# Relation attention: both layer normalisations applied on ScalarE, with a scale and a bias per row

## The chip, the core and the metric

One core of a Trainium2 chip runs the whole program. The metric is device time in microseconds (us). TensorE (PE), VectorE (DVE), ScalarE (ACT) and GpSimd (POOL) each run their own instructions in program order and wait for one another on semaphores; SyncE (SP) issues the transfers.

## What is computed

Two decoder layers over 16 sequences of 112 rows and 256 columns, six sub-layers in all. The change is in the fourth sub-layer, the relation attention of the second layer, and in the two normalisations around it:

```python
x = _layernorm(x + _L0_ffn_ref(x, ...), axis=-1)        # its last step is done at the head of the stage
x = _layernorm(x + _L1_attn_ref(x, ...), axis=-1)       # the stage itself

def _layernorm(x, axis=-1, eps=1e-05):
    m = jnp.mean(x, axis=axis, keepdims=True)
    v = jnp.var(x, axis=axis, keepdims=True)
    return (x - m) / jnp.sqrt(v + eps)

def _L1_attn_ref(x, ...):
    q, k, v = projections of x, 16 heads of 16
    logits = li[:, :, None, :] + lj[:, None, :, :] + rel_b       # three relations per pair of rows
    bias = einsum('bijk,hk->bhij', softmax(logits), logical_bias)
    scores = q @ k.T / scale + sigmoid(x @ gate_W.T + gate_b) * bias
    return (softmax(scores) @ v) @ Wo.T + bo
```

## The kernel before

The program runs six stages one after the other, with a barrier between them; `relation_attention` is the fourth. One sequence is one tile of 112 rows (partitions) by 256 columns. The stage is a software pipeline written out by hand: every engine runs the same loop `for n in range(-3, B + 2)`, called turn n below, and in a turn each engine works on several sequences at different steps. No planner orders anything; an engine does what is next in its own list, or waits.

In turn n:

- DVE sums the rows of sequence n+3 (line 1308), takes their mean and variance (1310 to 1314), adds the output projection of sequence n-2 to its rows (1318) and takes their mean and variance (1320 to 1324). Further down in the same turn it applies the first normalisation to sequence n+3 (line 1336: subtract the mean, multiply by the reciprocal deviation, counted on `x3`), and then the second to sequence n-2 (line 1346, counted on `x4`). Between and around these stand the softmax of the relations (1297 to 1302, 1339 to 1343), the addition of scores and relations (1269), the row maximum (1281) and copies out of PSUM, the copy of the turned rows `xt` (1349) last.
- POOL makes the relation terms of sequence n+1 in four quarters (`relations`, lines 1022 and 1027), copies the reciprocal sums of sequence n-2 into `rx` after the first quarter (1038), adds `bo` after the second (1042), raises the variance of sequence n+3 to the power -0.5 (`rstd`, line 93, semaphore `l3_rstd`), makes the third quarter, raises the variance of sequence n-2 (line 93 again, `ln_rstd`), and makes the fourth quarter.
- ACT applies 16 exponentials to the scores of sequence n-1 (line 1196), copies the first turned probabilities out of PSUM bank `A_BANK` (`turned(n-1, 0)`, line 1204) and the turned reciprocals (`rt`, 1216), makes the gate's exponential (1220), brings keys and queries of sequence n+2 out of PSUM (1223, 1227), copies the third turned probabilities (1204) and makes the relations' exponential `re` (1234). Then the next turn's exponentials follow.
- PE does the value side (1074), `turn_probs` 0, `turn_reciprocals` (1132), `turn_probs` 1, the relation columns (1084), keys and queries (1098), the output projection (1161), `turn_probs` 2 and 3 (1121), the scores (1067), `turn_rows` (1141, which waits for `x3`) and the values (1153).

`turn_reciprocals(n-2)` writes the same PSUM bank that `turned(n-1, 0)` reads, and so waits for it, and for `rx`:

```python
                    pe.wait_ge(s["rx"], b + 1)
                    if live(b + 1):
                        pe.wait_ge(s["pt_act"], 2 * (b + 1) + 1)
```

Turns -3 to -1 fill the pipeline, turns 15 to 17 empty it. A first normalisation exists in turns -3 to 12, a second in turns 2 to 17, relation terms in turns -1 to 14.

Of the kernel before, what the change touches and what calls it, by code (L numbers as in the profile page):

```python
# [7 lines left out]
ALU = mybir.AluOpType  # L8
# [892 lines left out]
def relation_attention(nc, ps, a, x2, ys, slot, gate0, x4):  # L901
# [6 lines left out]
    with Scope(nc) as m:  # L908
# [21 lines left out]
        xr = m.sb("d_xr", [S, U, D])  # L930
        x = m.sb("d_x", [S, KX, D])
        stats = m.sb("d_stats", [S, U, 6])
        agg = m.sb("d_agg", [S, U, 4])
        stats2 = m.sb("d_stats2", [S, U, 6])
        agg2 = m.sb("d_agg2", [S, U, 4])
        xt = m.sb("d_xt", [128, U, DK, S])
        qm = m.sb("d_qm", [128, U, DK, 2, S])
        kt = m.sb("d_kt", [128, U, DK, S])
# [24 lines left out]
        att = m.sb("d_att", [128, DK, S])  # L963
        s = m.sems("d", "weights ones ident0 ident hm pm mhalf vzero pre x3p x3 xt xt_sb kq kt qm vside lj side v ge ge1 gt coef rl rm rd re rs"
                   " rr rp rel0 rel1 rel score sc top ntop shift prob t_act t_dve pt_act pt_dve pv rinv rx r rt att o h1 h2 x4"
                   " l3_stats l3_aggr l3_vare l3_rstd ln_stats ln_aggr ln_vare ln_rstd")
        gathered = [m.sem(f"d_gathered{u}") for u in range(B)]
        loaded = [m.sem(f"d_loaded{u}") for u in range(U)]
        stored = [m.sem(f"d_stored{u}") for u in range(KX)]
# [1 line left out]
        def live(b):  # L971

            return 0 <= b < B
# [5 lines left out]
        with nc.Block() as block:  # L979
# [24 lines left out]
            @block.gpsimd  # L1004
            def _(pool):
                for b in range(B):
                    pool.indirect_dma_start(yg[:, b, :], None, ys[:, :], bass.IndirectOffsetOnAxis(ap=slot[:, b:b + 1], axis=0))\  # L1007
                        .then_inc(gathered[b], 16)
                    if b == 0:
                        nc.gpsimd.memset(ones[:, :], 1.0).then_inc(s["ones"], 1)  # L1010
                        nc.gpsimd.memset(mhalf[:, :], -0.5).then_inc(s["mhalf"], 1)
                        identity(nc, pool, s, ident[:, :])
                        head_mask(nc, pool, s, hm[:, :])
                nc.gpsimd.memset(vm[:, :, :, :], 0.0).then_inc(s["vzero"], 1)
                pool.wait_ge(s["mhalf"], 1)
                pool.wait_ge(s["weights"], WEIGHTS)

                def relations(b, r):

                    u, p = b % U, b % 2  # L1020
                    for name, out, k in (("rel0", rel0, 0), ("rel1", rel1, 1)):
                        nc.gpsimd.tensor_tensor(out[:, p, r, :, :].rearrange("p (j e) s -> p j e s", j=2),  # L1022
                                                ordered(coef[:, u, :, k])[:, r, :, :].unsqueeze(3).broadcast_to([S, 2, 2, S]),
                                                rp[:, u, k, :].unsqueeze(1).unsqueeze(1).broadcast_to([S, 2, 2, S]), ALU.mult).then_inc(s[name], 1)
                    pool.wait_ge(s["rel0"], b * Q + r + 1)
                    pool.wait_ge(s["rel1"], b * Q + r + 1)
                    nc.gpsimd.tensor_tensor(rel0[:, p, r, :, :], rel0[:, p, r, :, :], rel1[:, p, r, :, :], ALU.add).then_inc(s["rel"], 1)

                for n in range(-3, B + 2):
                    if live(n + 1):  # L1030
                        pool.wait_ge(s["rp"], n + 2)
                        pool.wait_ge(s["coef"], n + 2)
                        if n >= 1:
                            pool.wait_ge(s["sc"], (n - 1) * Q + Q)
                        relations(n + 1, 0)
                    if live(n - 2):
                        pool.wait_ge(s["rinv"], n - 1)
                        nc.gpsimd.tensor_copy(rx[:, :].rearrange("p (h d) -> p h d", h=H), rinv[:, :].unsqueeze(2).broadcast_to([S, H, HD])).then_inc(s["rx"], 1)
                    if live(n + 1):
                        relations(n + 1, 1)  # L1040
                    if live(n - 1):
                        nc.gpsimd.tensor_tensor(x[:, (n - 1) % KX, :], x[:, (n - 1) % KX, :], bo[:, :], ALU.add).then_inc(s["h1"], 1)
                    if live(n + 3):
                        rstd(nc, pool, s, n + 4, agg[:, (n + 3) % U, :], mhalf[:, :], ln="l3")
                    if live(n + 1):
                        relations(n + 1, 2)
                    if live(n - 2):
                        rstd(nc, pool, s, n - 1, agg2[:, (n - 2) % U, :], mhalf[:, :])
                    if live(n + 1):
                        relations(n + 1, 3)  # L1050

# [137 lines left out]
            def _(act):  # L1189
# [16 lines left out]
                for n in range(-3, B + 2):  # L1206
# [25 lines left out]
                    if live(n + 2):  # L1232
                        act.wait_ge(s["rd"], n + 3)
                        nc.scalar.activation(re[:, n % 2, :, :], rd[:, n % 2, :, :], ACT.Exp).then_inc(s["re"], 1)

            @block.vector
            def _(dve):
# [21 lines left out]
                for n in range(-3, B + 2):  # L1259
# [43 lines left out]
                    if live(y):  # L1303
# [5 lines left out]
                        dve.wait_ge(s["x3p"], y + 1)  # L1309
                        nc.vector.bn_stats(stats[:, y % U, :], x[:, y % KX, :]).then_inc(s["l3_stats"], 1)  # L1310
                        dve.wait_ge(s["l3_stats"], y + 1)
                        nc.vector.bn_aggr(agg[:, y % U, 0:2], stats[:, y % U, :]).then_inc(s["l3_aggr"], 1)
                        dve.wait_ge(s["l3_aggr"], y + 1)
                        nc.vector.tensor_scalar(agg[:, y % U, 2:3], agg[:, y % U, 1:2], LN_EPS, None, ALU.add).then_inc(s["l3_vare"], 1)
                    if live(o):
                        dve.wait_ge(s["o"], o + 1)
                        dve.wait_ge(s["h1"], o + 1)
# [1 line left out]
                        dve.wait_ge(s["h2"], o + 1)  # L1319
                        nc.vector.bn_stats(stats2[:, o % U, :], x[:, o % KX, :]).then_inc(s["ln_stats"], 1)  # L1320
                        dve.wait_ge(s["ln_stats"], o + 1)
                        nc.vector.bn_aggr(agg2[:, o % U, 0:2], stats2[:, o % U, :]).then_inc(s["ln_aggr"], 1)
                        dve.wait_ge(s["ln_aggr"], o + 1)
                        nc.vector.tensor_scalar(agg2[:, o % U, 2:3], agg2[:, o % U, 1:2], LN_EPS, None, ALU.add).then_inc(s["ln_vare"], 1)
                    if live(w):
                        dve.wait_ge(s["ge"], w + 1)
                        nc.vector.tensor_scalar(ge1[:, u, :], ge[:, u, :], 1.0, None, ALU.add).then_inc(s["ge1"], 1)
# [3 lines left out]
                        nc.vector.tensor_tensor(coef[:, u, :, :], lbias[:, :, :], gt[:, u, :].unsqueeze(2).broadcast_to([S, H, 3]), ALU.mult).then_inc(s["coef"], 1)  # L1331
                    if live(n - 1):
                        drain_turned(n - 1, 3)
                    if live(y):
                        dve.wait_ge(s["l3_rstd"], y + 1)
                        nc.vector.tensor_scalar(x[:, y % KX, :], x[:, y % KX, :], agg[:, y % U, 0:1], agg[:, y % U, 3:4], ALU.subtract, ALU.mult).then_inc(s["x3"], 1)
                    if live(w):
                        dve.wait_ge(s["re"], w + 1)
                        nc.vector.tensor_reduce(rs[:, p, :], re[:, p, :, :].rearrange("p r s -> p s r"), AX_X, ALU.add).then_inc(s["rs"], 1)
# [1 line left out]
                        nc.vector.reciprocal(rr[:, p, :], rs[:, p, :]).then_inc(s["rr"], 1)  # L1341
                        dve.wait_ge(s["rr"], w + 1)
                        nc.vector.tensor_tensor(rp[:, u, :, :], re[:, p, 0:2, :], rr[:, p, :].unsqueeze(1).broadcast_to([S, 2, S]), ALU.mult).then_inc(s["rp"], 1)  # L1343
                    if live(o):
                        dve.wait_ge(s["ln_rstd"], o + 1)
                        nc.vector.tensor_scalar(x[:, o % KX, :], x[:, o % KX, :], agg2[:, o % U, 0:1], agg2[:, o % U, 3:4], ALU.subtract, ALU.mult).then_inc(s["x4"], 1)
                    if live(y):
                        dve.wait_ge(s["xt"], y + 1)
                        nc.vector.tensor_copy(xt[:, y % U, :, :], ps[:, ROW_BANK, 0:DK * S].rearrange("p (k s) -> p k s", k=DK)).then_inc(s["xt_sb"], 1)
# [1077 lines left out]
```

## Time and profile before

| | |
|---|---|
| time, median of 3 runs | 1968.61 us (1965.08 to 1970.71) |
| the profiled execution's own time | 1978.35 us |
| its span, first to last instruction | 1976.6 us |
| PE / DVE / ACT / POOL busy over the span | 79% / 47% / 35% / 32% |
| mean granted TensorE clock | 0.866 |
| the stage of the change | about 572 to 890 us |

The profile was taken in one execution, which ran 9.7 us longer than the median. Times of the trace are microseconds from the start of its span. The stage takes about 318 us, 16% of the span; the other stages aren't touched by the change, so the whole difference has to arise there. A duration is the time from start to end of an instruction as recorded; two instructions that follow each other on an engine can overlap by about 0.1 us, so the time that one costs its engine is read from start to start.

### The profile page before, as it was taken

The page shows a single profiled execution, that of the slowest core. Times are in us where ns is not written, and L with a number is a line of the kernel's source. Part 1 is how long each engine was busy: PE and PEld are TensorE (multiplying, and loading weights), DVE is VectorE, ACT ScalarE, POOL GpSimd, SP SyncE. Part 2 cuts the span into 40 slices and gives each one's busy share as a digit, 9 for nine tenths or more (in the row PEclk, how much of TensorE's full clock was granted, in tenths as well). Part 3 has the DMA queues.
Part 4 walks back from the last instruction along what each step waited for, and adds up shares of the span by engine and source line. Part 5 has one row for each costly group of instructions (what it writes and reads, how often), then busy time and mean ns, then how long its engine had stood idle before and what let it go on. Part 6 is the DMA issues. An engine that isn't in the chain of part 4 may idle for free. (4 is left out here: it accounts for less than half of the span.)

```text
span 1976.6 us, 28672 instructions
## 1 busy us (share of the span) xinstructions
PE 1558.4 (79%) x9832; PEld 1123.0 (57%) x9832; DVE 932.3 (47%) x2480; ACT 685.4 (35%) x2089; POOL 624.8 (32%) x606
## 2 busy tenths in 40 slices
PE   4527761988926677665989999999889999999997
PEld 3316651877825566542555555555566667776664
DVE  5633441111128999952776777767712221111242
ACT  3213220111104555551666566656622111111110
POOL 0001233000048877741444444434530500001500
PEclk7667875999957878766898999989979999999998
DMA  2133418567520000005776667666752104440100
GB/s 62 46 103 112 136 50 267 197 234 259 177 81 8 15 13 11 8 10 160 227 208 179 193 198 203 199 185 193 237 163 85 46 11 135 150 150 29 47 16 19
DMA packets 188892, 238.34 MB, mean 121 GB/s; under 512 B 30130, under 2 KB 176050, under 8 KB 188268
## 3 DMA queue, kind: packets, MB, share of 16 engines
q1 hardware_dynamic: 179820, 226.56, 37.7%
q0 software_dynamic: 8960, 10.35, 1.8%
q8 instruction: 63, 1.03, 0.2%
q14 instruction: 49, 0.40, 0.1%
HBM read 170.02 MB, written 69.82 MB: 121 GB/s over the span
## 5 line engine op out<-in xcount | busy, mean ns | idle before, releaser
L1518 POOL TENSOR_TENSOR f_sc<-f_sc,f_mask 112x1500 f32<-112x1500 f32 x64 | 199.0, 3110 | 304.7 <-DVE f_sc L1793 304.7
L1702 ACT ACTIVATE f_sc<-f_sc,f_nmax 112x375 f32<-112x375 f32 x256 | 153.8, 604 | 7.0 <-DVE f_nmax L1801 7.0
L1609 PEld LDWEIGHTS ps<-f_ident,f_sc 112*125 112x125 f32 x768 | 97.3, 194 | 83.0 <-issue 64.9
L2288 DVE TENSOR_TENSOR g_h<-ps,g_sil 128x448 f32<-128x448 f32 x64 | 40.0, 625 | 206.0 <-ACT g_sil L2161 205.9
L1609 PE MATMUL ps<-f_ident,f_sc 112*125 112x112 f32 x768 | 120.3, 295 | 13.9 <-ACT f_sc L1702 7.1
L1793 DVE TENSOR_TENSOR f_sc<-ps,f_rel_in 112x750 f32<-112x750 f32 x128 | 115.5, 933 | 32.8 <-PE ps L1554 32.5
L1801 DVE CUSTOM_DVE_ANT_0 f_sc<-f_sc,ps 112x375 f32<-112x375 f32 x256 | 122.8, 536 | 0.0
L2161 ACT ACTIVATE g_sil<-ps 128x448 f32<-128x448 f32 x64 | 34.8, 544 | 249.1 <-PE ps L2056 249.1
L1022 POOL TENSOR_TENSOR d_rel<-d_coef,d_rp 112x448 f32<-112x448 f32 x128 | 119.5, 953 | 5.3 <-DVE d_rp L1343 5.3
L1695 ACT ACTIVATE f_pt<-ps 125x448 f32<-125x448 f32 x192 | 96.3, 534 | 71.2 <-PE ps L1609 70.8
L2056 PE MATMUL ps<-xt,sg 128*128 128x448 f32 x256 | 108.5, 547 | 0.9 <-ACT g_yd L2177 0.6
L2056 PE MATMUL ps<-xt,su 128*128 128x448 f32 x256 | 107.9, 544 | 0.0
L1573 PE MATMUL ps<-f_pe,f_qr 32*112 32x375 f32 x512 | 91.7, 556 | 17.1 <-DVE f_sc L1793 13.6
L2070 PE MATMUL ps<-sd,g_h 128*128 128x256 f32 x448 | 101.6, 379 | 0.0
L2070 PEld LDWEIGHTS ps<-sd,g_h 128*128 128x128 f32 x448 | 85.1, 190 | 21.2 <-issue 11.0
L1822 DVE COPY f_rel_out<-ps 112x750 f32<-112x750 f32 x64 | 60.1, 940 | 76.6 <-PE ps L1573 76.6
L766 PE MATMUL ps<-c_xt,c_w 128*128 128x128 f32 x672 | 90.5, 299 | 6.6 <-ACT c_xt L795 6.6
L1196 ACT ACTIVATE d_sc<-d_sc,d_shift 112x112 f32<-112x112 f32 x256 | 95.2, 378 | 0.0
L1554 PE MATMUL ps<-f_kt,f_qc 32*112 32x375 f32 x512 | 86.5, 532 | 9.8 <-ACT f_kt L1760 4.7
L766 PEld LDWEIGHTS ps<-c_xt,c_w 128*128 128x128 f32 x672 | 86.5, 212 | 12.4 <-ACT c_xt L795 10.1
L862 DVE TENSOR_SCALAR c_ht<-ps,c_b 128x128 f32<-128x128 f32 x84 | 23.6, 344 | 130.0 <-PE ps L766 130.0
L1007 POOL DMA_INDIRECT d_yg<-ys,slot x16 | 14.8, 928 | 219.4 <-POOLq L35 214.9
(370 smaller groups left out, 3208.1 us busy)
## 6 DMA issues: line engine op xcount, KB each, us to landing
c_w<-in_L_ffn_W SPq DMA_DIRECT2D x42, 1024.0 KB
rel<-f_rel_out SPq DMA_DIRECT2D x64, 658.0 KB, 4.3
f_rel_in<-rel SPq DMA_DIRECT2D x64, 656.2 KB, 5.9
g_rg<-in_L_ffn_rg SPq DMA_DIRECT2D x8, 1024.0 KB, 11.4
g_ru<-in_L_ffn_ru SPq DMA_DIRECT2D x8, 1024.0 KB, 12.7
g_rd<-in_L_ffn_rd SPq DMA_DIRECT2D x8, 1024.0 KB, 10.8
b_ct<-in_ctx_T SPq DMA_DIRECT2D x16, 375.0 KB
b_cr<-in_ctx SPq DMA_DIRECT2D x16, 375.0 KB
```

Source lines behind the costliest of these rows:

```text
L766: mm = nc.tensor.matmul(ps[:, bank, col:col + MT], w1[:, u, k, f * 128:(f + 1) * 128], xt[:, u, k, :], start=k == 0, stop=k == DK - 1)
L1022: nc.gpsimd.tensor_tensor(out[:, p, r, :, :].rearrange("p (j e) s -> p j e s", j=2), ordered(coef[:, u, :, k])[:, r, :, :].unsqueeze(3).br ...
L1196: op = nc.scalar.activation(sc[:, b % 2, r, g, :], sc[:, b % 2, r, g, :], ACT.Exp, bias=shift[:, b % 2, 4 * r + g:4 * r + g + 1], accum_ou ...
L1518: nc.gpsimd.tensor_tensor(part, part, mask[:, n % 2, :].unsqueeze(1).broadcast_to([S, 4, C]), ALU.mult).then_inc(s["mul"], 1)
L1573: mm = nc.tensor.matmul(ps[0:S, r, 0:C], qr[rows, b % 2, j, e, :], pe_t[rows, j, :], start=True, stop=True)
L1609: mm = nc.tensor.transpose(ps[0:CP, t, r * S:(r + 1) * S], sc[:, 4 * g + r, c * CP:(c + 1) * CP], ident[:, :])
L1695: nc.scalar.activation(out, src.rearrange("p (k s) -> p k s", s=S), ACT.Copy).then_inc(s["drained"], 1)
L1702: op = nc.scalar.activation(sc[:, h, :], sc[:, h, :], ACT.Exp, bias=nmax[:, h:h + 1], scale=-1.0, accum_out=rsum[:, b % 2, head:head + 1])
L1793: nc.vector.tensor_tensor(sc[:, part, :], ps[0:S, 2 * half:2 * half + 2, 0:C], rel_in[:, g, 2 * half:2 * half + 2, :], ALU.add).then_inc(s ...
L1801: op = nc.vector.tensor_tensor_reduce(sc[:, h, :], sc[:, h, :], ps[0:S, MASK_BANK, 0:C], scale=-1.0, scalar=3.0e38, op0=ALU.add, op1=ALU.m ...
L2056: mm = nc.tensor.matmul(ps[:, u % 2 + bank, 0:HALF], wt[:, k, f * 128:(f + 1) * 128], xt[:, k, cols], start=k == 0, stop=k == DK - 1)
L2070: mm = nc.tensor.matmul(ps[:, 4 + i // 2, i % 2 * D:(i % 2 + 1) * D], h[:, f % 2, i * 128:(i + 1) * 128], sd[:, f, :], start=f == 0 and i ...
```

## The change

Both applications move from DVE to ACT, where one instruction computes scale times x plus bias with a scale and a bias per row. The scale is the reciprocal deviation; the bias, minus the mean times the reciprocal deviation, has to be made first: DVE negates the mean (one column), and POOL multiplies it by the reciprocal deviation (one column, `norm_shift`), right behind each `rstd`. ACT applies both at the end of its turn, behind `re` and ahead of the next turn's exponentials: first to sequence n+3, then to sequence n-2. The remaining waits of the diff guard buffers that are used again four or more turns later.

```diff
+                def norm_shift(n, agg, ln):
+                    pool.wait_ge(s[ln + "_rstd"], n)
+                    pool.wait_ge(s[ln + "_neg"], n)
+                    nc.gpsimd.tensor_tensor(agg[:, 4:5], agg[:, 4:5], agg[:, 3:4], ALU.mult).then_inc(s[ln + "_shift"], 1)
@@ POOL, turn n
                     if live(n - 1):
+                        pool.wait_ge(s["x3"], n)
                         nc.gpsimd.tensor_tensor(x[:, (n - 1) % KX, :], x[:, (n - 1) % KX, :], bo[:, :], ALU.add).then_inc(s["h1"], 1)
                     if live(n + 3):
                         rstd(nc, pool, s, n + 4, agg[:, (n + 3) % U, :], mhalf[:, :], ln="l3")
+                        norm_shift(n + 4, agg[:, (n + 3) % U, :], "l3")
                     if live(n + 1):
                         relations(n + 1, 2)
                     if live(n - 2):
                         rstd(nc, pool, s, n - 1, agg2[:, (n - 2) % U, :], mhalf[:, :])
+                        norm_shift(n - 1, agg2[:, (n - 2) % U, :], "ln")
                     if live(n + 1):
                         relations(n + 1, 3)
@@ ACT, end of turn n
                         nc.scalar.activation(re[:, n % 2, :, :], rd[:, n % 2, :, :], ACT.Exp).then_inc(s["re"], 1)
+                    if live(n + 3):
+                        q = (n + 3) % U
+                        act.wait_ge(s["l3_shift"], n + 4)
+                        nc.scalar.activation(x[:, (n + 3) % KX, :], x[:, (n + 3) % KX, :], ACT.Identity, bias=agg[:, q, 4:5], scale=agg[:, q, 3:4]).then_inc(s["x3"], 1)
+                    if live(n - 2):
+                        q = (n - 2) % U
+                        act.wait_ge(s["ln_shift"], n - 1)
+                        nc.scalar.activation(x[:, (n - 2) % KX, :], x[:, (n - 2) % KX, :], ACT.Identity, bias=agg2[:, q, 4:5], scale=agg2[:, q, 3:4]).then_inc(s["x4"], 1)
@@ DVE, turn n (o = n - 2, y = n + 3)
                         nc.vector.tensor_scalar(agg[:, y % U, 2:3], agg[:, y % U, 1:2], LN_EPS, None, ALU.add).then_inc(s["l3_vare"], 1)
+                        nc.vector.tensor_scalar(agg[:, y % U, 4:5], agg[:, y % U, 0:1], -1.0, None, ALU.mult).then_inc(s["l3_neg"], 1)
...
                         nc.vector.tensor_scalar(agg2[:, o % U, 2:3], agg2[:, o % U, 1:2], LN_EPS, None, ALU.add).then_inc(s["ln_vare"], 1)
+                        nc.vector.tensor_scalar(agg2[:, o % U, 4:5], agg2[:, o % U, 0:1], -1.0, None, ALU.mult).then_inc(s["ln_neg"], 1)
...
-                    if live(y):
-                        dve.wait_ge(s["l3_rstd"], y + 1)
-                        nc.vector.tensor_scalar(x[:, y % KX, :], x[:, y % KX, :], agg[:, y % U, 0:1], agg[:, y % U, 3:4], ALU.subtract, ALU.mult).then_inc(s["x3"], 1)
...
-                    if live(o):
-                        dve.wait_ge(s["ln_rstd"], o + 1)
-                        nc.vector.tensor_scalar(x[:, o % KX, :], x[:, o % KX, :], agg2[:, o % U, 0:1], agg2[:, o % U, 3:4], ALU.subtract, ALU.mult).then_inc(s["x4"], 1)
```

## Rows read from the trace of the kernel before

**Rows 1.** Windows, 655 to 836: busy time (and instructions) of each engine, clock, DMA

```profile
655.00:836.00 181.00, 126.65 (x1241) 108.10 (x1240) 166.56 (x342) 98.03 (x430) 139.52 (x161) 0.79 0.04 11
```

**Rows 2.** Timeline of POOL: start, duration, line, operation, tiles, [idle before <- releaser]

```profile
644.71 0.56 POOL L93 TENSOR_TENSOR d_agg<-d_agg,d_mhalf 112x1 f32<-112x1 f32 x1 [2.93 <-DVE d_agg L1314]
...
679.46 0.55 POOL L93 TENSOR_TENSOR d_agg<-d_agg,d_mhalf 112x1 f32<-112x1 f32 x1 [2.00 <-DVE d_agg L1314]
...
734.36 0.55 POOL L93 TENSOR_TENSOR d_agg<-d_agg,d_mhalf 112x1 f32<-112x1 f32 x1 [2.92 <-DVE d_agg L1314]
734.87 1.84 POOL L1022 TENSOR_TENSOR d_rel<-d_coef,d_rp 112x448 f32<-112x448 f32 x2
736.85 1.14 POOL L1027 TENSOR_TENSOR d_rel<-d_rel 112x448 f32<-112x448 f32 x1
737.94 0.56 POOL L93 TENSOR_TENSOR d_agg<-d_agg,d_mhalf 112x1 f32<-112x1 f32 x1
...
745.11 0.39 POOL L1038 COPY d_rx<-d_rinv 112x256 f32<-112x256 f32 x1
```

**Rows 3.** Timeline of ACT in turns 7 and 8

```profile
737.11 0.47 ACT L1234 ACTIVATE d_re<-d_rd 112x336 f32<-112x336 f32 x1
737.48 0.38 ACT L1196 ACTIVATE d_sc<-d_sc,d_shift 112x112 f32<-112x112 f32 x1
...
746.04 0.54 ACT L1204 ACTIVATE d_pt<-ps 112x448 f32<-112x448 f32 x1 [2.52 <-PE ps L1121]
```

**Rows 4.** Timeline of PE: `turn_reciprocals` of turns 4, 7, 8 and 13

```profile
673.75 0.41 PE L1132 MATMUL ps<-d_ident,d_rx 112*128 112x112 f32 x2 [1.16 <-POOL d_rx L1038]
...
727.73 0.64 PE L1132 MATMUL ps<-d_ident,d_rx 112*128 112x112 f32 x2 [0.80 <-POOL d_rx L1038]
...
746.73 0.61 PE L1132 MATMUL ps<-d_ident,d_rx 112*128 112x112 f32 x2 [0.73 <-ACT d_pt L1204]
...
836.90 0.64 PE L1132 MATMUL ps<-d_ident,d_rx 112*128 112x112 f32 x2 [0.84 <-POOL d_rx L1038]
```

**Rows 5.** Timeline of DVE in turn 7: a one-column operation and both applications

```profile
735.97 0.15 DVE L1324 TENSOR_SCALAR d_agg<-d_agg 112x1 f32<-112x1 f32 x1
...
738.51 1.04 DVE L1336 TENSOR_SCALAR d_x<-d_x,d_agg 112x256 f32<-112x256 f32 x1
...
741.80 0.40 DVE L1346 TENSOR_SCALAR d_x<-d_x,d_agg 112x256 f32<-112x256 f32 x1
```

**Rows 6.** Groups by line: line, engine, tiles, count | busy us, mean ns | idle before

```profile
L1027 POOL TENSOR_TENSOR d_rel<-d_rel 112x448 f32<-112x448 f32 x64 | 72.5, 1133 | 9.2
...
L1227 ACT ACTIVATE d_qm<-ps,d_bqm,d_pms 128x112 f32<-128x112 f32 x64 | 23.3, 456 | 0.0
...
L1042 POOL TENSOR_TENSOR d_x<-d_x,d_bo 112x256 f32<-112x256 f32 x16 | 11.6, 724 | 0.0
...
L1220 ACT ACTIVATE d_ge<-d_side 112x16 f32<-112x16 f32 x16 | 3.3, 209 | 53.3 <-DVE d_side L1272 53.3
```

**Rows 7.** Who waited for whom in the stage: in total, times, longest

```profile
DVE d_sc L1269 <- POOL d_rel L1027: 3.6, 4, 1.1
```

**Rows 8.** Timelines of ACT, POOL and DVE where the pipeline empties (turns 14 to 17)

```profile
858.59 0.38 ACT L1196 ACTIVATE d_sc<-d_sc,d_shift 112x112 f32<-112x112 f32 x1
...
864.53 0.52 ACT L1204 ACTIVATE d_pt<-ps 112x448 f32<-112x448 f32 x1
...
869.71 0.55 ACT L1204 ACTIVATE d_pt<-ps 112x448 f32<-112x448 f32 x1 [3.73 <-PE ps L1121]
...
859.69 0.55 POOL L93 TENSOR_TENSOR d_agg<-d_agg,d_mhalf 112x1 f32<-112x1 f32 x1
...
870.33 0.55 POOL L93 TENSOR_TENSOR d_agg<-d_agg,d_mhalf 112x1 f32<-112x1 f32 x1 [5.93 <-DVE d_agg L1324]
...
889.16 0.55 POOL L93 TENSOR_TENSOR d_agg<-d_agg,d_mhalf 112x1 f32<-112x1 f32 x1 [5.78 <-DVE d_agg L1324]
...
889.74 0.41 DVE L1346 TENSOR_SCALAR d_x<-d_x,d_agg 112x256 f32<-112x256 f32 x1 [0.67 <-POOL d_agg L93]
```

More of the change, by code:

```diff
@@ L932, in relation_attention @@
         stats = m.sb("d_stats", [S, U, 6])
-        agg = m.sb("d_agg", [S, U, 4])
+        agg = m.sb("d_agg", [S, U, 5])
         stats2 = m.sb("d_stats2", [S, U, 6])
-        agg2 = m.sb("d_agg2", [S, U, 4])
+        agg2 = m.sb("d_agg2", [S, U, 5])
         xt = m.sb("d_xt", [128, U, DK, S])
@@ L965, in relation_attention @@
                    " rr rp rel0 rel1 rel score sc top ntop shift prob t_act t_dve pt_act pt_dve pv rinv rx r rt att o h1 h2 x4"
-                   " l3_stats l3_aggr l3_vare l3_rstd ln_stats ln_aggr ln_vare ln_rstd")
+                   " l3_stats l3_aggr l3_vare l3_rstd l3_neg l3_shift ln_stats ln_aggr ln_vare ln_rstd ln_neg ln_shift")
         gathered = [m.sem(f"d_gathered{u}") for u in range(B)]
@@ L1311, in _ @@
                         dve.wait_ge(s["l3_stats"], y + 1)
+                        if y >= U:
+                            dve.wait_ge(s["x3"], y - U + 1)
                         nc.vector.bn_aggr(agg[:, y % U, 0:2], stats[:, y % U, :]).then_inc(s["l3_aggr"], 1)
@@ L1321, in _ @@
                         dve.wait_ge(s["ln_stats"], o + 1)
+                        if o >= U:
+                            dve.wait_ge(s["x4"], o - U + 1)
                         nc.vector.bn_aggr(agg2[:, o % U, 0:2], stats2[:, o % U, :]).then_inc(s["ln_aggr"], 1)
```

## Prediction

> **What bounds the kernel now.** I read first the busy times by window, restricted to the steady part of the stage; the page's shares mix six stages. In the 181 us from 655 to 836, which are ten turns, DVE is busy 166.6 us, POOL 139.5, PE 126.7 and ACT 98.0 [rows 1]. DVE looks like the bound, at 92%, and ACT like the engine with room. But a busy share only says who has room on average; the change also alters who waits for whom, so I then followed one turn through the four timelines. The reader is to see three loops there that close once per turn, each of about the same length.
>
> The DVE loop: the copy of `xt` releases PE's value side, PE works through to the output projection, DVE continues with line 1318 and reaches the next `xt` through both applications. The POOL loop: the turn's first `rstd` (734.36), third quarter, second `rstd` (737.94), fourth quarter, next first quarter, `rx` (745.11), `turn_reciprocals` on PE (746.73), relation columns, statistics on DVE, next `rstd` [rows 2, 4]. The ACT loop: `re` (737.11), 16 exponentials from 737.48, then `turned(.., 0)`, for which `turn_reciprocals` waits on PE [rows 3, 4]. ACT was idle for 2.52 us before `turned` at 746.04, because PE wasn't there yet [rows 3]; the POOL loop is so near that `turn_reciprocals` waits now for `rx`, now for ACT [rows 4]. None of the three has much slack: `turn_reciprocals` is the point through which all go.
>
> **The change part by part.**
>
> *What DVE loses.* Lines 1336 and 1346 took 1.04 and 0.40 us in turn 7 [rows 5]; against that stand two one-column operations of at most 0.15 us, the price of line 1324 [rows 5]. So DVE's loop gets 1.04 + 0.40 - 0.30 = 1.14 us shorter per turn. That counts only if DVE's loop still sets the turn.
>
> *What ACT gets.* No row has a 256-column activation with scale and bias per row out of SBUF. Line 1227 does it on 112 columns in 0.456 us [rows 6]; 16 columns cost 0.209 us [rows 6] and 336 columns 0.47 us [rows 3], so a column costs 0.26/320 = 0.8 ns, and 256 columns an estimated 0.456 + 144 x 0.0008 = 0.58 us. Successive activations overlap by 0.10 us (737.11 + 0.47 against 737.48, [rows 3]), so each delays what follows by 0.48 us. The first application needs nothing that is late: its shift is there some 0.9 us after 734.36, while `re` ends at 737.58 [rows 2, 3]. PE's `turn_rows` gets `x3` a little before DVE's version had it, which nobody needs earlier.
>
> *What POOL gets.* Each `rstd` is followed by a wait for its own result and a one-column product. The wait is 0.14 us, as between lines 1022 and 1027, where POOL also waits for itself (734.87 + 1.84 against 736.85, [rows 2]). The product isn't in the trace. Two-input POOL operations cost 0.724 us for 256 columns and 1.133 for 448 [rows 6], which points to 0.18 us for one column; one column of the power costs 0.55 us [rows 2]. I take 0.20, as a product is of the kind of the first; the ends are 0.10 (if part of the fixed time overlaps) and 0.55. Together 0.35 us behind each `rstd`, called P below.
>
> *The new wait, and what queues behind it.* The second application waits for `ln_shift`, which POOL makes behind its third quarter. In ACT's list the next turn's exponentials stand behind it, behind those `turned(.., 0)`, and for that PE's `turn_reciprocals` waits. Before, DVE waited for that `rstd` and came to it late enough to find it done. From one first `rstd` on POOL to the next `turn_reciprocals` on PE the new chain is:
>
> - first to second `rstd`: 3.58 us before (734.36 to 737.94, [rows 2]), now 3.58 + P = 3.93;
> - second `rstd` to the application: 0.55 + 0.35 + about 0.05 for the signal = 0.95;
> - the application: 0.48;
> - exponentials to `turned`: 5.94, from a turn where ACT wasn't idle (858.59 to 864.53, [rows 8]);
> - `turned` to `turn_reciprocals`: 0.69 (746.04 to 746.73, [rows 3, 4]).
>
> The sum is 11.99 us. The POOL loop grows too: 734.36 to `rx` at 745.11 and its 0.39 us were 11.14, with 2P 11.84; it stays just under.
>
> *Before, the same stretch* is had by difference. From 644.71 (first `rstd` of turn 2) to 836.90 (`turn_reciprocals` of turn 13) are 192.19 us [rows 2, 4]: eleven such stretches and ten of the other kind, `turn_reciprocals` to the next first `rstd`. Of these ten, eight took about 6.60 us (727.73 to 734.36) and two, in which PE's own instructions were shorter (0.41 against 0.64 us for line 1132), 5.71 (673.75 to 679.46) [rows 2, 4]: 64.2 us. That leaves 128.0 us, or 11.63 each. The change does not touch the other kind. So turns 2 to 12 cost 11 x (11.99 - 11.63) = +4.0 us.
>
> *Filling the pipeline.* DVE waits there four times for the last quarter of the relation terms, up to 1.1 us [rows 7]; in turns -1, 0 and 1 one P lies between `rstd` and that quarter, and it is on the path: 3 x 0.35 = 1.05. The very first application has no cover at all: P + 0.58 - 0.41 (889.74's price, [rows 8]) = 0.5. Together +1.6 us.
>
> *Emptying it.* In turns 13 to 15 there is no first application and no `re` in the end to hide anything, and the exponentials follow `turned` directly. Turn 14: the second `rstd` at 859.69 lets the exponentials start at 859.69 + 0.95 + 0.48 = 861.12 instead of 858.59: +2.5 us. Turn 15: `rstd` at 870.33, so 871.76 instead of 869.71 + 0.45: +1.6 beyond what came before [rows 8]. Turn 17: `rstd` at 889.16, end of the application before 890.15, now 889.16 + 0.95 + 0.58 = 890.69: +0.5 [rows 8]. Together +4.6 us.
>
> *Hidden or nothing:* the negations lie beside PE's work; POOL's wait for `x3` ahead of `bo` asks for a result made three turns earlier; the guards on `agg` likewise. If DVE were the last to arrive the negations would cost 0.3 us a turn, 3.3 in all.
>
> **Sum:** 4.0 + 1.6 + 4.6 = +10.2 us. Against the profiled execution that is 1978.35 + 10.2 = 1988.6; against the median of the runs, which is 9.7 us lower, 1978.8. The step changes no other stage, so I carry the difference to the median.
>
> The Trainium skill ("ScalarE: Activation LUTs", Rules for kernel authors) says to do additions and products on VectorE and not on ScalarE. The rows agree in part: 0.40 us where POOL is idle, but 1.04 where it isn't, against my 0.58 on ACT. By that rule each application would be dearer here, and by the rows the wait ahead of it is what is dear.
>
> **The rivals.**
>
> *Faster: DVE was the bound.* If ACT's exponentials never hold up `turn_reciprocals`, eleven turns get 1.14 us shorter: -12.5, so 1956 us. For it speaks DVE's 92%. Against it: the exponentials start at 734.36 + 3.93 + 0.95 + 0.48 = 739.72 instead of 737.48, 2.24 us later, and DVE's gain takes 1.14 us off the 2.52 us that ACT had to spare; it decides where the delay is below the 1.4 us left. That would need `ln_shift` some 0.9 us earlier than I reckon. The Trainium skill ("Perfetto Trace Analysis", Optimizing Scalar/DVE Operations) says that moving work to Scalar may make sense where DVE is saturated, which is this case. Chance 0.09.
>
> *No change.* With the product at 0.10 us the 29 places where P counts (22 in the turns, 4 filling, 3 emptying) give 2.9 us back; with PE's short instructions in six of ten turns rather than two, 4 x 0.89 = 3.6 more. Then 1978.8 - 6.5 = 1972.3. For it: the three loops are within 0.5 us of each other, and a turn is 18.1 us. Chance 0.17.
>
> *Dearer product.* At 0.55 us per product the 29 places cost another 29 x 0.35 = 10.2 us: 1989.0. For it: the power is the nearest row in shape, one column. Against it: a power is more work than a product, and the additions are the nearest in kind. Chance 0.14.
>
> *It doesn't do what it says:* DVE's 1.04 us is partly a wait for POOL, which may reappear at its next two-input operation. That takes the gain from the first rival and leaves the forecast, in which DVE isn't last; it has no time of its own.
>
> **How the numbers follow.** The forecast (wait for `ln_shift`, product near 0.2) has 0.60, at 1978.8; the rivals 0.09, 0.17 and 0.14. A measurement of this kernel can tell about 0.3%, 5.9 us, from no change. Slower by more are the forecast and the dear product, 0.60 + 0.14 = 0.74; within it the second rival, 0.17; faster by more the first, 0.09. The range reaches from 1967, just below no change, leaving out the faster case, to 1991, above the dear product.
>
> **What would show it.** In the profile after, ACT should wait at the second application for POOL about 1.2 us in turns 2 to 12 (739.24 against `x3`'s end near 738.0) and some 2 us in turns 14 and 15; the exponentials should start more than 2 us after `re`; `turn_reciprocals` should wait for ACT nearly always; DVE's idle time should grow by more than it was relieved of. The product's row tells its price at once. I am wrong if ACT's wait at the second application is near zero, or if DVE's busy time in the steady part stays near nine tenths of it with shorter turns.

## The result, and the profile after

The changed kernel takes 1982.69 us in the median of 11 runs, against 1968.61 before. The ratio is 1.0053, 95% interval 1.0030 to 1.0075: slower by 10.4 us (5.9 to 14.8). The two medians lie 14.1 us apart; the size used below is that of the ratio, which has an interval. Forecast was +10.2 us and 1978.8; the median after lies 3.9 us above that, inside the range.

The profiled execution of the kernel after took 1988.85 us, the longest of the 11, with a span of 1987.1 and a granted clock of 0.867 (before 0.866). In the page's first part DVE's share fell from 47% to 46% and ACT's stayed at 35%: this view all but hides the change. The windows view of the same 181 us as [rows 1] (columns: busy time of PE, PE's weight load, DVE, ACT, POOL, then clock, DMA share and GB/s) shows it:

```profile
655.00:836.00 181.00, 118.99 (x1230) 103.45 (x1231) 147.25 (x335) 104.97 (x437) 140.25 (x178) 0.81 0.04 11
```

DVE fell from 166.56 to 147.25 us, from 92% to 81%, and the stage got longer all the same. The work taken off DVE came back as waits. The view of who waited for whom in the whole stage of the kernel after (total us, times, longest):

```profile
PE ps L1140 <- ACT d_pt L1212: 53.8, 14, 4.4
...
DVE d_rl L1313 <- PE ps L1092: 24.5, 14, 2.7
...
ACT d_x L1250 <- POOL d_agg L1021: 21.4, 15, 4.8
...
DVE d_sc L1285 <- POOL d_rel L1032: 13.6, 10, 2.2
...
PE ps L1140 <- POOL d_rx L1043: 5.3, 1, 5.3
```

Read from the third line up. ACT waits at the second application (1250) for POOL's product (1021), 21.4 us in all. Therefore PE's `turn_reciprocals` (1140) waits for ACT in 14 of its 15 waits. Before, ACT and `rx` took turns, and where ACT was named in turns 5 to 12 it had itself stood idle 2.5 to 3.6 us for PE, as in [rows 3]; now its copy (1212) follows its exponentials without a pause in turns 3 to 13. Therefore DVE waits 24.5 us for PE's relation columns (1092). The fourth line answers to [rows 7].

Turn 7 on POOL and ACT, kernel after, answers to [rows 2, 3]. First POOL's timeline (start, duration, line, tiles, [idle before <- releaser]):

```profile
736.49 0.55 POOL L93 TENSOR_TENSOR d_agg<-d_agg,d_mhalf 112x1 f32<-112x1 f32 x1 [3.31 <-DVE d_agg L1332]
737.11 0.19 POOL L1021 TENSOR_TENSOR d_agg<-d_agg 112x1 f32<-112x1 f32 x1
737.26 1.83 POOL L1027 TENSOR_TENSOR d_rel<-d_coef,d_rp 112x448 f32<-112x448 f32 x2
...
740.32 0.55 POOL L93 TENSOR_TENSOR d_agg<-d_agg,d_mhalf 112x1 f32<-112x1 f32 x1
740.95 0.19 POOL L1021 TENSOR_TENSOR d_agg<-d_agg 112x1 f32<-112x1 f32 x1
...
747.23 0.40 POOL L1043 COPY d_rx<-d_rinv 112x256 f32<-112x256 f32 x1
```

ACT's timeline of the same turn, and the second application of turns 14, 15 and 17:

```profile
739.66 0.47 ACT L1242 ACTIVATE d_re<-d_rd 112x336 f32<-112x336 f32 x1
740.03 0.59 ACT L1246 ACTIVATE d_x<-d_x,d_agg 112x256 f32<-112x256 f32 x1
741.18 0.60 ACT L1250 ACTIVATE d_x<-d_x,d_agg 112x256 f32<-112x256 f32 x1 [0.56 <-POOL d_agg L1021]
741.69 0.37 ACT L1204 ACTIVATE d_sc<-d_sc,d_shift 112x112 f32<-112x112 f32 x1
...
747.63 0.52 ACT L1212 ACTIVATE d_pt<-ps 112x448 f32<-112x448 f32 x1
...
863.88 0.60 ACT L1250 ACTIVATE d_x<-d_x,d_agg 112x256 f32<-112x256 f32 x1 [2.06 <-POOL d_agg L1021]
...
876.78 0.60 ACT L1250 ACTIVATE d_x<-d_x,d_agg 112x256 f32<-112x256 f32 x1 [0.93 <-POOL d_agg L1021]
...
897.14 0.60 ACT L1250 ACTIVATE d_x<-d_x,d_agg 112x256 f32<-112x256 f32 x1 [4.79 <-POOL d_agg L1021]
```

PE's timeline of the kernel after, `turn_reciprocals` of turns 8 and 13, answers to [rows 4]:

```profile
748.30 0.61 PE L1140 MATMUL ps<-d_ident,d_rx 112*128 112x112 f32 x2 [2.90 <-ACT d_pt L1212]
...
840.25 0.60 PE L1140 MATMUL ps<-d_ident,d_rx 112*128 112x112 f32 x2 [2.91 <-ACT d_pt L1212]
```

The chain stands there link by link: first `rstd` 736.49, second 740.32, application 741.18, exponentials 741.69, `turned` 747.63, `turn_reciprocals` 748.30, together 11.81 us. On PE the wait was 0.73 us in [rows 4] and is 2.90 now.

For the comparisons below the stage is cut as in the prediction: *filling* from the stage's first `rstd` to that of turn 2, *turns* from there to `turn_reciprocals` of turn 13, *emptying* from there to the end of the last application. Before: 71.07 + 192.19 + 53.25 = 316.51 us; after: 71.82 + 195.57 + 57.49 = 324.88, so +8.4 in one profiled execution of each. *The chain* is first `rstd` to `turn_reciprocals`, *the rest* is `turn_reciprocals` to the next first `rstd`.

### The profile page after: what moved, and what is told of

The parts are those of the page before. It is cut to its first block and busy times, and to the rows that moved or that the text cites. A ratio compares the mean times of both kernels' runs of the same rounds, so it can differ in the third digit from the quotient of the medians.

```text
span 1987.1 us, 28792 instructions
## 1 busy us (share of the span) xinstructions
PE 1552.1 (78%) x9832; PEld 1119.7 (56%) x9832; DVE 909.4 (46%) x2480; ACT 701.3 (35%) x2121; POOL 629.5 (32%) x638
## 5 line engine op out<-in xcount | busy, mean ns | idle before, releaser
L1838 DVE COPY f_rel_out<-ps 112x750 f32<-112x750 f32 x64 | 60.1, 939 | 76.9 <-PE ps L1589 76.9
L766 PEld LDWEIGHTS ps<-c_xt,c_w 128*128 128x128 f32 x672 | 84.6, 209 | 12.5 <-ACT c_xt L795 10.2
```

What stands on the lines that cost most here:

```text
L766: mm = nc.tensor.matmul(ps[:, bank, col:col + MT], w1[:, u, k, f * 128:(f + 1) * 128], xt[:, u, k, :], start=k == 0, stop=k == DK - 1)
```

## The experiments

Three claims are to be told apart: that the place of the second application on ACT costs the time (my theory), that POOL's products cost it by making POOL's loop the longest (first rival), and that activations are simply dear on ACT wherever they stand (second rival). Sums are of one execution; verdicts go by the ratio of the runs to those of the kernel before on the same chip.

| kernel | filling | turns | emptying | all | chain | ratio (95%) |
|---|---|---|---|---|---|---|
| before | 71.07 | 192.19 | 53.25 | 316.51 | 11.20 to 12.37 | 1 |
| after | 71.82 | 195.57 | 57.49 | 324.88 | 11.80 to 11.82 | 1.0053 (1.0030 to 1.0075) |
| e1_late | 73.16 | 188.76 | 54.47 | 316.39 | 11.20 to 11.42 | 0.9984 (0.9959 to 1.0008) |
| e2_twice | 73.47 | 202.19 | 56.87 | 332.53 | 12.35 to 12.45 | 1.0077 (1.0051 to 1.0103) |
| e3_first_only | 72.62 | 187.93 | 51.58 | 312.13 | 10.98 to 11.39 | 0.9971 (0.9942 to 1.0000) |
| e4_dve_shift | 71.44 | 192.76 | 57.12 | 321.32 | 11.53 to 11.63 | 1.0028 (1.0005 to 1.0052) |
| e5_late_dve | 72.38 | 181.97 | 50.57 | 304.92 | 10.68 to 10.70 | 0.9935 (0.9910 to 0.9961) |
| e6_late_dve_rx | 71.15 | 180.80 | 53.92 | 305.87 | 10.96 to 10.98 | 0.9929 (0.9905 to 0.9953) |
| e7_before_rx | 70.34 | 194.37 | 53.68 | 318.39 | 10.77 to 11.94 | 1.0017 (0.9993 to 1.0040) |
| e8_first_rx | 71.78 | 181.20 | 53.53 | 306.51 | 9.66 to 11.42 | 0.9953 (0.9930 to 0.9975) |
| e9_mixed | 71.80 | 180.61 | 53.90 | 306.31 | 9.66, then 10.40 to 10.55 | 0.9949 (0.9929 to 0.9969) |

### e1_late: the second application later in ACT's list

It goes behind the gate's exponential of the next turn, where ACT stands idle for PE anyway. Both products and both applications stay.

```diff
+                    if live(n - 3):          # behind the gate's exponential of turn n
+                        second_norm(n - 3)
...
-                    if live(n - 2):          # end of turn n
-                        q = (n - 2) % U
-                        act.wait_ge(s["ln_shift"], n - 1)
-                        nc.scalar.activation(x[:, (n - 2) % KX, :], ...).then_inc(s["x4"], 1)
+                second_norm(B - 1)           # behind the loop
```

> The changed kernel with one move: ScalarE applies the second normalisation not at the end of its turn, ahead of the exponentials, but in the next turn behind the gate's exponential, where it idled about 5 us for the keys. Everything else (negations, product on POOL, first application) stays. Two stretches of the trace measure it: first rstd of turn 2 to turn_reciprocals of turn 13 (192.2 us in the kernel before, 195.6 in the changed one), and from there to the end of the last application (53.2 and 57.5). My theory, that the wait for the shift holds up the exponentials and through them turn_reciprocals: the stretch from first rstd to turn_reciprocals falls from 11.81 to about 11.2 us, where POOL's own way to rx ends, so about 189 us, and the emptying returns to 53 to 54 us; in all 10 us under the changed kernel, about 2 under the kernel before. Rival, the wait is a symptom and DVE or PE ends the turn anyway: 195 us and 57 us, no gain. Rival, DVE was the bound all along: 12 us under the kernel before.

The wait at that application is gone, the turns took 188.76 us against 195.57 after, and the ratio is 0.9984, which can't be told from the kernel before. The slowdown is gone with both activations still on ACT, so the second rival falls. What is last at `turn_reciprocals` changed too, by the waits of e1_late:

```profile
PE ps L1140 <- POOL d_rx L1043: 38.9, 12, 4.2
...
PE ps L1140 <- ACT d_pt L1212: 10.8, 3, 4.4
```

With ACT's wait out of the way POOL's loop is next, as late as before: the first rival holds for this kernel, though not for the one of the change. The stage as a whole is level with the kernel before, where a gain of about 2 us was expected; filling took 73.16 us, and why stays open.

### e2_twice: each product made twice

```diff
+                    nc.gpsimd.tensor_tensor(agg[:, 5:6], agg[:, 4:5], agg[:, 3:4], ALU.mult).then_inc(s[ln + "_first"], 1)
+                    pool.wait_ge(s[ln + "_first"], n)
                     nc.gpsimd.tensor_tensor(agg[:, 4:5], agg[:, 4:5], agg[:, 3:4], ALU.mult).then_inc(s[ln + "_shift"], 1)
```

> The changed kernel with POOL's one-column product done twice behind each rstd (once into a spare column, with a wait for itself), so that its cost is doubled. The product took 0.19 us and the wait for itself about 0.1, so about 0.3 us is added per rstd. My theory, that POOL's chain to the second application is the path: both additions of a turn count, 0.6 x 11 = +7 us on the 195.6 us of turns 2 to 13, and about +1 on the 57.5 us of emptying, ACT's waits at the second application not shorter. Rival, POOL's chain has slack: neither stretch moves by more than 1 us.

First to second `rstd` took 4.11 us (after 3.84, before 3.58): a product with its wait costs 0.26 to 0.27 us. The chain grew from 11.81 to about 12.40, by twice that and a little, and the turns by 6.62 us. The waits of e2_twice:

```profile
PE ps L1142 <- ACT d_pt L1214: 57.9, 14, 4.4
...
ACT d_x L1252 <- POOL d_agg L1023: 25.2, 14, 2.4
```

So the products are on the chain through ACT, not beside it. Emptying did not grow (-0.6, with about +1 expected); why, stays open. By the ratio, e2_twice and the changed kernel overlap (1.0051 to 1.0103 against 1.0030 to 1.0075); only the trace separates them, by 7.65 us.

### e3_first_only: the second application back on DVE

```diff
-                        norm_shift(n - 1, agg2[:, (n - 2) % U, :], "ln")
...
+                    if live(o):              # DVE, at its old place
+                        dve.wait_ge(s["ln_rstd"], o + 1)
+                        nc.vector.tensor_scalar(x[:, o % KX, :], ..., ALU.subtract, ALU.mult).then_inc(s["x4"], 1)
```

The second application on ACT and its negation are left out with it.

> Half of the change: ScalarE applies the first normalisation only, with negation and product for it; the second one stays on DVE as in the kernel before. My theory, that only the second one's wait costs: no wait of ScalarE between the first application and the exponentials; turns 2 to 13 take 185 to 189 us (192.2 before), since DVE's loop loses 0.9 us a turn and POOL's loop, 10.9 us of its 11.6, ends next; emptying 53 us as before; the start of the stage +0.5 us. In all 4 to 6 us under the kernel before. Rival, putting work on ScalarE costs by itself, since it stands ahead of the exponentials: turns 2 to 13 at 194 us or more. Rival, DVE's time is only regrouped, since it waits for POOL at its next operation instead: 192 us.

The turns took 187.93 us, 4.3 less than before, and emptying 51.58. The ratio, 0.9971 (0.9942 to 1.0000), lies between no change and a small gain. The first application on ACT does no harm; the whole loss belongs to the second: 324.88 - 312.13 = 12.8 us in the traces. In the waits of e3_first_only, `rx` is now last ten times and ACT five:

```profile
PE ps L1139 <- POOL d_rx L1043: 15.7, 10, 4.2
PE ps L1139 <- ACT d_pt L1211: 13.7, 5, 4.4
```

### e4_dve_shift: the bias made by DVE in one step, nothing added to POOL

```diff
-                    nc.gpsimd.tensor_tensor(agg[:, 4:5], agg[:, 4:5], agg[:, 3:4], ALU.mult)   # and both negations
+                        nc.vector.tensor_scalar(agg[:, y % U, 4:5], agg[:, y % U, 0:1], agg[:, y % U, 3:4], -1.0, ALU.mult, ALU.mult).then_inc(s["l3_shift"], 1)
```

The same stands for `agg2` and `ln_shift`, each behind a wait for its `rstd`. ACT's list is that of the change.

> The changed kernel with the shift made by DVE in one operation (mean times reciprocal deviation times -1, one column) in place of the negation on DVE and the product on POOL; ScalarE's order stays, so it still waits for the second shift ahead of the exponentials. My theory: first to second rstd return from 3.84 to 3.58 us, and the stretch from first rstd to turn_reciprocals from 11.81 to about 11.5; 3 us off turns 2 to 13 (192.7), the emptying changes by under 1 us. So POOL's product is the smaller part of the cost and the order on ScalarE the larger. Rival, POOL's product is the cost: turns 2 to 13 at 190 us or less and the emptying near 53.

First to second `rstd` is back at 3.58 us, yet the chain took 11.53 to 11.63 and ACT is still last in 14 of 15 waits, by the waits of e4_dve_shift:

```profile
PE ps L1133 <- ACT d_pt L1205: 43.5, 14, 4.4
...
ACT d_x L1243 <- DVE d_agg L1352: 14.5, 10, 4.8
```

ACT waits for DVE's one-column operation instead of POOL's product, and the ratio stays above 1, though its interval overlaps that of the change. In the trace 3.6 of the 8.4 us are gone: the turns are back at 192.76 us (192.19 before), while emptying stays at 57.12. So POOL's additions are a part of the loss, by making ACT's wait longer, and the place of the application is the rest. POOL's own loop was not the longest: `rx` was done 0.90 to 0.99 us ahead of `turn_reciprocals` here, and 0.46 to 0.68 us ahead in the changed kernel (turns 3 to 13 of the two traces). With that the first rival falls.

### e5_late_dve: both edits, e1_late and e4_dve_shift

```diff
+                        second_norm(n - 3)   # ACT, behind the gate's exponential, as in e1_late
...
+                        nc.vector.tensor_scalar(agg2[:, o % U, 4:5], ...).then_inc(s["ln_shift"], 1)   # as in e4_dve_shift
```

> Both mendings together: the second application in the next turn behind the gate's exponential, and the shifts made by DVE, so that POOL has no product. My theory, that after the wait is gone POOL's way from the first rstd to rx is the end of the turn: it loses the two products (0.52 us), so first rstd to turn_reciprocals falls from about 11.3 us (late application alone) to 10.8, turns 2 to 13 from 188.8 to 184 or 185 us; emptying 54 us; in all 6 us under the kernel before. Rival, DVE or PE ends the turn there: 188 us, as with the late application alone.

0.9935 (0.9910 to 0.9961): medians of 1959.40 us against 1971.21, faster by 11.8 us. That is about twice the 6 us expected: the turns took 181.97 us where 184 or 185 were expected and emptying 50.57 where 54 was; the shorter emptying is not explained. The chain is 10.69, 1.12 us under that of the change, where the two edits alone took 0.5 and 0.23 off. They don't add up singly because the chain ends on the later of two: with one edit POOL's `rx` stays late, with the other ACT. A turn of e5_late_dve on ACT's timeline:

```profile
746.90 0.21 ACT L1225 ACTIVATE d_ge<-d_side 112x16 f32<-112x16 f32 x1
747.00 0.59 ACT L1209 ACTIVATE d_x<-d_x,d_agg 112x256 f32<-112x256 f32 x1
```

The second application follows the gate's exponential with no wait.

### e6_late_dve_rx, e7_before_rx, e8_first_rx: `rx` ahead of the first quarter

In e5_late_dve `rx` was last 12 times. POOL's copy moves ahead of the first quarter of the relations, once in e5_late_dve, once alone in the kernel before, once in e3_first_only.

```diff
+                    if live(n - 2):          # POOL, ahead of relations(n + 1, 0)
+                        pool.wait_ge(s["rinv"], n - 1)
+                        nc.gpsimd.tensor_copy(rx[:, :].rearrange("p (h d) -> p h d", h=H), ...).then_inc(s["rx"], 1)
                     if live(n + 1):
                         relations(n + 1, 0)
-                    if live(n - 2):
-                        pool.wait_ge(s["rinv"], n - 1)
-                        nc.gpsimd.tensor_copy(rx[:, :].rearrange("p (h d) -> p h d", h=H), ...).then_inc(s["rx"], 1)
```

> The same as the run before, and POOL makes rx ahead of the first quarter of the relation terms instead of behind it. My theory: POOL's way to turn_reciprocals loses some 3 us and is no bound any more; what ends next is ScalarE (re, first application, exponentials, turned: 3.2 + 0.5 + 5.9 + 0.7 = 10.3 us) or DVE (11.9 less 1.1 = 10.8 us), so 10.4 to 10.8 us; turns 2 to 13 at 181 to 185 us; 8 to 11 us under the kernel before. Rival, DVE's loop is the bound already without this: no difference from the run before.

> Control: the kernel before with rx ahead of the first quarter, nothing else. My theory, that DVE's loop ends the longer turns there (11.9 us) and POOL only the shorter (11.2 us, where ScalarE is 0.1 us behind): turns 2 to 13 at 191 to 192 us (192.2 before), no measurable difference. Rival, POOL's loop was the bound of the kernel before: 185 us or less, and then the gain of the run before has nothing to do with the change.

> The half change (first application alone on ScalarE) with rx ahead of the first quarter. Ten of its fifteen turns waited for rx. My theory: they get shorter only down to DVE's loop, from 11.1 to about 10.8 us; turns 2 to 13 at 184 to 187 us (187.9 without), 5 to 7 us under the kernel before. Rival, POOL was its bound alone: 182 us or less.

e6_late_dve_rx: 0.9929, not to be told from e5_late_dve. The chain is 10.96 to 10.98, longer than e5_late_dve's and above the 10.4 to 10.8 that were expected. POOL is last nowhere any more; a wait of ACT at the first application has taken its place. The waits of e6_late_dve_rx, then DVE's and ACT's timelines of one turn:

```profile
ACT d_x L1246 <- DVE d_agg L1351: 43.7, 11, 38.3
...
PE ps L1133 <- ACT d_pt L1205: 39.5, 15, 4.4
```

```profile
736.26 0.99 DVE L1348 TENSOR_TENSOR d_coef<-d_lbias,d_gt 112x48 f32<-112x48 f32 x1
737.18 0.20 DVE L1351 TENSOR_SCALAR d_agg<-d_agg 112x1 f32<-112x1 f32 x1
...
737.41 0.60 ACT L1246 ACTIVATE d_x<-d_x,d_agg 112x256 f32<-112x256 f32 x1 [0.58 <-DVE d_agg L1351]
```

DVE makes the first bias only behind its gate operations (1348), and ACT stands 0.58 us for it. Of the 43.7 us in the waits, 38.3 are the wait at the head of the stage. That the turns still took 180.80 us, just under the 181 to 185 expected, comes from the rest, 60.1 us in ten turns against 64.4 in e5_late_dve: five of the ten were short, at 5.28 to 5.65 us (last section).

e7_before_rx: 1.0017 (0.9993 to 1.0040), no difference, with 194.37 us in the turns where 191 to 192 were expected. All 15 waits of `turn_reciprocals` are put down to ACT there, but in turns 3 to 13 ACT had itself stood idle 0.79 to 5.30 us for PE's `turn_probs`, which come behind the value side, and the value side had waited for DVE's `xt`. So it is DVE's loop through PE, and not ACT's, that ends these turns, at 11.93 or 11.94 us in eight of eleven; the copy's move by itself brings nothing to the kernel before.

e8_first_rx: 0.9953 (0.9930 to 0.9975), with 181.20 us in the turns where 184 to 187 were expected; 182 or less was the number of its rival, that POOL alone had been the bound. Against e3_first_only the trace gains 5.6 us, but the two intervals overlap, so that gain is not shown by the runs.

### e9_mixed: the first bias by negation and POOL's product again

From e6_late_dve_rx, to take away ACT's wait at the first application; the second bias stays with DVE.

```diff
+                        norm_shift(n + 4, agg[:, (n + 3) % U, :], "l3")
...
+                        nc.vector.tensor_scalar(agg[:, y % U, 4:5], agg[:, y % U, 0:1], -1.0, None, ALU.mult).then_inc(s["l3_neg"], 1)
...
-                        nc.vector.tensor_scalar(agg[:, y % U, 4:5], agg[:, y % U, 0:1], agg[:, y % U, 3:4], -1.0, ALU.mult, ALU.mult).then_inc(s["l3_shift"], 1)
```

> The late second application with rx first, and the first shift again by negation on DVE and product on POOL, where it is ready early; the second shift stays on DVE. In the run with both shifts on DVE ScalarE waited 0.5 to 0.6 us a turn for the first shift, which DVE makes behind the gate's operations. My theory, that ScalarE's chain ends the turn there: first rstd to turn_reciprocals falls from 10.97 us by that wait to 10.4 us, turns 2 to 13 to about 175 us, 14 to 16 us under the kernel before. Rival, DVE's or POOL's chain is just behind: 10.7 to 11.0 us, turns 2 to 13 at 178 to 181 us, 10 to 12 us under the kernel before.

A turn of e9_mixed on ACT's timeline:

```profile
740.29 0.47 ACT L1248 ACTIVATE d_re<-d_rd 112x336 f32<-112x336 f32 x1
740.66 0.59 ACT L1252 ACTIVATE d_x<-d_x,d_agg 112x256 f32<-112x256 f32 x1
741.15 0.38 ACT L1203 ACTIVATE d_sc<-d_sc,d_shift 112x112 f32<-112x112 f32 x1
```

The wait is gone and the chain took 10.40 to 10.55 us, as expected, in ten of eleven stretches (9.66 in the first). But the turns took 180.61 us, as in e6_late_dve_rx, and not the 175 expected, and by the ratio the gain is 10.1 us where 14 to 16 were expected. The rest took 6.59 or 6.60 us in nine of ten turns and 6.80 in one, where e6_late_dve_rx had five of ten between 5.28 and 5.65. The chain gave 6.2 us and the rest took 6.0 back (last section).

## Why the prediction was right, and where its steps missed

**The second application's wait: right as the path, its growth too large.** The chain was to be 11.99 us and took 11.80 to 11.82 in all eleven turns. Its links, forecast and measured: first to second `rstd` 3.93 and 3.83, on to the application 0.95 and 0.86, the application 0.48 and 0.51, exponentials 5.94 and 5.94, `turned` to `turn_reciprocals` 0.69 and 0.67. ACT's wait in turns 2 to 12 was 0.46 to 1.79 us, 1.15 in the mean, with 1.2 forecast; the exponentials start 741.69 - 739.66 = 2.0 us after the start of `re` in turn 7, and 1.9 to 3.3 in turns 2 to 12. e1_late shows that this wait is the cause, and e4_dve_shift that the products are only a part of it. But 0.18 us too much in the chain weighs double in the difference: against the stretch before it grew by 0.17 us a turn and not by 0.36, +1.8 us in all and not +4.0.

**POOL's product, mis-sized as P.** It takes 0.19 us (0.20 forecast), but POOL waits only 0.08 us for the power's result (740.32 + 0.55 to 740.95), not 0.14, and the next operation overlaps its end. So P is 3.84 - 3.58 = 0.26 instead of 0.35, and e2_twice repeats it with 0.27. That is most of what the chain is short of. POOL's loop, forecast at 11.84 to the end of `rx`, took 747.23 + 0.40 - 736.49 = 11.14, as long as in [rows 2] although two products were added. The stretch of [rows 2] held 0.33 us of waiting for DVE's relation terms (1343), which the forecast took for work; in the five stretches before that had no such wait the loop took 10.71 or 10.72, and after, with none anywhere, 11.13 to 11.36.

**The rest of the turn, wrong.** I held it unchanged at 64.2 us for ten turns (64.1 when every turn is read); it took 65.7. The two short ones of [rows 4], 5.71 us with PE's shorter instructions, did not come back (eight of 6.59 or 6.60, and 6.36 and 6.53). The forecast put this term at nothing. Its +1.5 hides the chain's shortfall: the turns cost 195.57 - 192.19 = +3.4 against 4.0 forecast, +1.8 of it from the chain and +1.5 from the rest. That the turns come out near the forecast is luck: two errors of opposite sign.

**Filling, too dear.** +0.75 instead of +1.6. The very first application cost what was forecast (first to second `rstd` of the stage 11.15 and 11.68, so 0.53 against 0.5); the three P ahead of the last quarters brought 0.2 in place of 1.05. They lay mostly beside other work.

**Emptying, right.** +4.24 against +4.6. From `turn_reciprocals` of turn 13 the exponentials start 24.14 us later (840.25 to 864.39) where 21.69 stood before (836.90 to 858.59): +2.45 with 2.5 forecast. ACT's wait at the second application was 2.06 us in turn 14, but 0.93 in turn 15, where some 2 was forecast. The next exponentials brought +1.3 with 1.6, the last +0.5 with 0.5.

**The sum.** +8.4 in the trace against +10.2; without the rest, which was not forecast, it would be +6.8. The runs' +10.4 agrees better than the trace does, and that is partly chance: two executions of the same kernel differ by more than these 2 us.

**DVE's loop, under-sized, and last in six of eleven turns before.** I took 1.04 and 0.40 us from turn 7. Over ten turns of the kernel before, lines 1336 and 1346 show this (instructions by tile; ns shortest/median/longest):

```profile
L1336 DVE TENSOR_SCALAR d_x<-d_x,d_agg x10: 900/973/1042, 666.7 to 829.9; 112x256 f32<-112x256 f32 x10
L1346 DVE TENSOR_SCALAR d_x<-d_x,d_agg x10: 399/826/1251, 670.0 to 833.1; 112x256 f32<-112x256 f32 x10
```

Line 1346 took either 0.40 or about 1.25 us, five times each, so its median is a mean of the two. In the mean 1.8 us went, and two negations of 0.144 came: 1.5 off each turn rather than 1.14. In the kernel after this did not count, since DVE was not last. In the kernel before its loop was last more often than not: six of the eleven stretches (11.93 to 12.37 us) close through DVE's `xt` and PE's value side (1074), as PE's timeline ahead of [rows 4] shows for turn 8, and the other five (11.20 to 11.22) through `rx`:

```profile
742.56 2.05 PE L1074 MATMUL ps<-d_wv,d_xt 128*112 128x256 f32 x4 [0.71 <-DVE d_xt L1349]
744.39 0.80 PE L1076 MATMUL ps<-d_wside,d_xt 128*112 128x19 f32 x4
745.03 0.97 PE L1121 MATMUL ps<-d_ident,d_sc 112*112 112x112 f32 x4
```

After the change all eleven take about 11.81: the six lost 1.2 us together and the five gained 3.0, which is the +1.8 above. So the prediction's faster rival, DVE as the bound, was right for six of the eleven turns before; ACT's wait came out longer than the relief. The Trainium skill ("Perfetto Trace Analysis", Optimizing Scalar/DVE Operations) says that moving work to Scalar may make sense where DVE is saturated. The measurements tell where: not at the place of this change (1.0053), but at one where ACT idles, with the bias made by DVE and not by POOL (0.9935).

## What to carry to other kernels

An engine's busy share says who could take work, and not where in its list: an operation moved to an idle engine brings its wait along, and everything behind it in that engine's order waits too. Put it where the engine idles anyway, and make its last input as early as its owner can; here the same two activations cost 10 us at one place, no measurable time with the second at another, and gave 12 us there once the bias no longer came from POOL. Where several loops close at nearly the same length, relieve them together, for an edit that shortens one ends at the next.

## What the runs showed of the hardware

**The granted clock of single turns.** The same 12 relation columns on PE took 1.34 us in turn 4 of the kernel before and 2.45 in turn 7; `turn_reciprocals` just ahead of them took 0.41 and 0.64 [rows 4]. The windows view of the kernel before (columns as above) in these two stretches, and of the kernel after in turn 7:

```profile
674.00:676.20 2.20, 2.20 (x24) 2.20 (x23) 2.13 (x5) 0.46 (x2) 2.06 (x3) 1.00 0.01 4
728.90:731.40 2.50, 2.50 (x16) 2.50 (x15) 1.60 (x6) 0.00 (x0) 2.36 (x3) 0.50 0.00 0
```

```profile
731.00:733.50 2.50, 2.50 (x16) 2.50 (x14) 0.91 (x2) 0.00 (x1) 2.04 (x3) 0.50 0.00 0
```

The clock was at its upper level, 2.4 GHz (1.00), in the first and at the lower, 1.2 GHz (0.50), in the others; PE was busy throughout in each. Ahead of them PE had stood 1.16 us for `rx` in turn 4 and 0.80 in turn 7. The value side shows the two levels too: 2.05 us in turn 8 at a clock of 0.50, 1.12 in turn 7 at 1.00. Of the eleven stretches before, the five that `rx` ended are those in which the value side ran at the upper level, so the loop through DVE and PE is longer or shorter than POOL's as that clock goes. Between turns with the short and the long relation columns the rest differs by 0.9 us, as much as the edits above move. In the one profiled execution of each it went against e9_mixed, as the windows view of 655 to 836 shows, e6_late_dve_rx first and then e9_mixed:

```profile
655.00:836.00 181.00, 126.36 (x1290) 110.59 (x1288) 158.35 (x355) 113.31 (x477) 148.56 (x172) 0.84 0.04 12
```

```profile
655.00:836.00 181.00, 131.51 (x1326) 115.03 (x1321) 162.35 (x360) 114.56 (x488) 150.39 (x183) 0.80 0.04 12
```

The clock is lower (0.80 against 0.84), and the ten rests took 66.1 us against 60.1. What decides which turn gets which level was not tried and stays open.

**One column is not held up by POOL.** DVE's second application, 256 columns, took 0.40 us in the five turns of the kernel before in which POOL's next operation began 0.15 or 0.16 us behind it, and 1.25 us in the five in which one of POOL's (1027, 1.13 us) had begun 0.03 or 0.04 us ahead of it. The second negation (line 1346 of the kernel after), one column, ran in all ten of these turns of the kernel after while POOL was at work on the relation terms, and took the same time in each. Instructions by tile:

```profile
L1346 DVE TENSOR_SCALAR d_agg<-d_agg x10: 142/144/145, 664.4 to 830.7; 112x1 f32<-112x1 f32 x10
```

The Trainium skill ("SBUF — State Buffer", SBUF: two separate sides) says that DVE's faster modes and POOL take a shared port pair as a whole and for a whole instruction. The two times of the second application fit that; the one-column operation shows no such wait.
